# Twenty-one of the forty-one routing steps moved from VectorE to GpSimd, in the turns of the attention

## The chip, the cores and the metric

The kernel runs on one core of one Trainium2 chip. The time is that of one launch in device microseconds (us). Five queues of the core matter: TensorE (PE in the profile), VectorE (DVE), ScalarE (ACT), GpSimd (POOL) and SyncE (SP, which issues most transfers). Each works through its own list of instructions in program order, and the lists meet only at semaphores.

## What is computed

```python
xn = _layernorm(x)                       # x: 32 batches of 512 tokens, 256 channels
out = x + attention(xn) + experts(xn)    # 16 heads of 16, causal, with a slope per head

# the routing, which is what the change is about
probs = softmax(xn @ Wr)                 # 8 experts
topk_probs, topk_experts = top_k(probs, 2)
onehot = one_hot(e_flat, E)              # e_flat: both choices of every token, in order
pos = take(cumsum(onehot, axis=1) - onehot, e_flat)
keep = pos < capacity                    # 80 places for each expert in each batch
buf[e_flat, b, pos] += x_rep * keep      # a token without a place is dropped
y = relu(buf @ W1 + b1) @ W2 + b2
out_tok = y[e_flat, b, pos] * keep * p_flat
```

## The kernel before

The program has two phases. In the first, `attention_phase`, there is one **turn** for each of the 32 batches, and a turn `i` has 24 points `k` (eight pairs of heads by three units). At each point TensorE makes the row maxima of a pair that lies four pairs ahead and the scores of the present pair, VectorE reduces the maxima (`maximum`, L670), and ScalarE takes the exponential (`exps`, L885). GpSimd clears the upper triangle of `probs` (`mask`, L541), splits rows into two halves of 16 bits (`split_y`, L531 and L533, and `split_x`, L522 and L524) and refines the inverse root of the layer norm in sixteen tiny instructions (`root`, L505 to L512). Small pieces of the neighbouring batches are hung onto fixed points: products for the next batch, the layer norm of the batch after it (`statistics`, `guess`, and `scale_x` at k = 14 to 17, L639), transposes of y at k = 13 and 15 and of x at k = 21 and 23 (L952), and the projection at 17 and 19. Turns 1 to 14 run as a hardware loop; the turns from 15 on (`EARLY`) are written out one by one.

In the second phase, `expert_phase`, the experts run over blocks of 640 slots, each made of eight batches. A token's row must lie in its slot before its block is read, and for that its routing must be done. The routing works on a group `h` of eight batches at a time, four groups in all, as a chain of 41 steps in `Routing.step` on tables of 128 partitions by 32 token tiles by 8 experts (256 numbers a partition). Each step counts up the semaphore `made`, and each waits for the one before it. Step 21 reads the counts that TensorE has summed from `taken` and `before` (`Routing.count`). Between steps 1 and 2 ScalarE makes an exponential.

Groups 0 and 1 are routed beside the attention, from turns 15 and 22 on (`ROUTED_FROM`); `age` is the turn less that first turn. Groups 2 and 3 are routed in the expert phase, with a table of their own that the change leaves alone. In turns 22 to 29 GpSimd also sends the rows of group 0 to their slots (`senders.complete`, then eight indirect transfers a turn, L1336, two at a time between its other pieces).

In the program before, all 41 steps of groups 0 and 1 are on VectorE, one a point, after the maximum of that point (`between`). With k written before the colon and the step behind it, the table is `ROUTED_AT`:

```python
ROUTED_AT = ({3: 0, 7: 1, 11: 2, 12: 3, 18: 4, 20: 5, 23: 6}, {3: 7, 7: 8, 11: 9, 12: 10, 18: 11, 20: 12, 23: 13},
             {3: 14, 7: 15, 11: 16, 12: 17, 18: 18, 20: 19, 23: 20}, {18: 22, 20: 23, 23: 24},
             {3: 25, 7: 26, 11: 27, 12: 28, 18: 29, 20: 30, 23: 31},
             {3: 32, 7: 33, 11: 34, 12: 35, 18: 36, 20: 37, 23: 38}, {3: 39, 7: 40})
```

Step 21 stands in `evacuate`, at age 3 and k = 13, behind the count that TensorE makes at k = 12.

Of the kernel before, what the change touches and what calls it, by code (L numbers as in the profile page):

```python
# [31 lines left out]
E, HF = 8, 1024  # L32
# [3 lines left out]
GB = 8  # L36
GS = GB * CAP
# [54 lines left out]
def attention_phase(nc, top, x, waT, wpT, wr, w1, w2, c_krows, c_ident, c_ident32, c_maskT, c_blank, c_tri, c_erank, c_slot, c_token,  # L92
# [10 lines left out]
    with ExitStack() as ctx:  # L103
# [221 lines left out]
        def run_turns(eng, turn):  # L325
# [4 lines left out]
            for n in range(EARLY, NB - 2):  # L330
# [2 lines left out]
            turn(NB - 1, norm=False, front=False)  # L333


        ROUTED_AT = ({3: 0, 7: 1, 11: 2, 12: 3, 18: 4, 20: 5, 23: 6}, {3: 7, 7: 8, 11: 9, 12: 10, 18: 11, 20: 12, 23: 13},
# [35 lines left out]
        with nc.Block() as block:  # L372
# [124 lines left out]
            def _(pool):  # L497
# [108 lines left out]
            def _(dve):  # L606
# [184 lines left out]
                def between(i, k, norm):  # L791

                    for h, age in staged(i):
                        if k in ROUTED_AT[age]:
                            routing.step(dve, h, ROUTED_AT[age][k], None)

                    if norm:
                        if k in (5, 6, 9, 10):
                            statistics(i + 2, (5, 6, 9, 10).index(k))
                        if k == 10:  # L800
                            guess(i + 2)
                        if k in (14, 15, 16, 17):
                            scale_x(i + 2, (14, 15, 16, 17).index(k))
                    see_share(i, k)
# [370 lines left out]
class Routing:  # L1175
# [44 lines left out]
        pe.matmul(bank, self.tri[:, 1], self.before[:].rearrange(flat), start=False, stop=True, skip_group_check=True  # L1220
                  ).then_inc(self.counted, 1)

    def step(self, dve, h, n, bank):
        N, made, done = self.N, self.made, self.STEPS * h
        one, pk, t0, t1, oh = self.one, self.pk, self.t0, self.t1, self.oh
        taken, before = self.taken, self.before
        lg = self.logits[:, h * GB:(h + 1) * GB].rearrange("p b j e -> p (b j) e")

        def bc(v):
            return v.rearrange("p (n o) -> p n o", o=1).to_broadcast([P, N, E])  # L1230

        if n or h:
            dve.wait_ge(made, done + n)
        if n == 0:
            dve.tensor_reduce(one[:, 0], lg, AX.X, ALU.max).then_inc(made, 1)
        elif n == 1:
            dve.tensor_tensor(t0[:], lg, bc(one[:, 0]), ALU.subtract).then_inc(made, 1)
        elif n == 2:
            dve.wait_ge(self.exp_made, h + 1)
            dve.tensor_reduce(one[:, 1], t1[:], AX.X, ALU.add).then_inc(made, 1)  # L1240
        elif n == 3:
            dve.reciprocal(one[:, 3], one[:, 1]).then_inc(made, 1)
        elif n == 4:
            dve.tensor_tensor(t0[:], t1[:], bc(one[:, 3]), ALU.mult).then_inc(made, 1)
        elif n in (5, 11):
            dve.tensor_reduce(pk[:, n // 11], t0[:], AX.X, ALU.max).then_inc(made, 1)
        elif n in (6, 12):
            dve.tensor_tensor(t1[:], t0[:], bc(pk[:, n // 12]), ALU.is_equal).then_inc(made, 1)
        elif n in (7, 13):
            dve.wait_ge(self.landed, 3 * 16)  # L1250
            dve.tensor_tensor(t1[:], t1[:], self.erank[:].rearrange("p (o e) -> p o e", o=1).to_broadcast([P, N, E]),
                              ALU.mult).then_inc(made, 1)
        elif n in (8, 14):
            dve.tensor_reduce(one[:, 2], t1[:], AX.X, ALU.max).then_inc(made, 1)
        elif n in (9, 15):
            dve.tensor_tensor(oh[:, n // 15], t1[:], bc(one[:, 2]), ALU.is_equal).then_inc(made, 1)
        elif n == 10:
            dve.scalar_tensor_tensor(t0[:], oh[:, 0], -2.0, t0[:], ALU.mult, ALU.add).then_inc(made, 1)
        elif n == 16:
            dve.tensor_tensor(taken[:].rearrange("p b j e -> p (b j) e"), oh[:, 0], oh[:, 1], ALU.add).then_inc(made, 1)  # L1260
        elif n == 17:
            dve.memset(before[:, :, 0, :], 0.0).then_inc(made, 1)
        elif n in (18, 19, 20):
            j = n - 17
            dve.tensor_tensor(before[:, :, j, :], before[:, :, j - 1, :], taken[:, :, j - 1, :], ALU.add).then_inc(made, 1)
        elif n == 21:
            dve.wait_ge(self.counted, h + 1)
            dve.tensor_copy(t0[:], bank.rearrange("p (n e) -> p n e", e=E)).then_inc(made, 1)
        elif n == 22:
            dve.tensor_scalar(t1[:], t0[:], CAP - 0.5, None, ALU.is_lt).then_inc(made, 1)  # L1270
        elif n == 23:
            dve.tensor_tensor(t1[:], t1[:], taken[:].rearrange("p b j e -> p (b j) e"), ALU.mult).then_inc(made, 1)
        elif n == 24:
            at = t0[:].rearrange("p (b j) e -> p b j e", j=NT)
            for j in range(NT):
                last = dve.tensor_tensor(at[:, :, j], self.slot_of[:], at[:, :, j], ALU.add)
            last.then_inc(made, 1)
        elif n in (25, 31):
            dve.tensor_tensor(lg, t1[:], oh[:, n // 31], ALU.mult).then_inc(made, 1)
        elif n in (26, 32):  # L1280
            dve.tensor_reduce(one[:, 1], lg, AX.X, ALU.add).then_inc(made, 1)
        elif n in (27, 33):

            dve.tensor_scalar(one[:, 1], one[:, 1], -NOWHERE, NOWHERE + h * E * GS, ALU.mult, ALU.add).then_inc(made, 1)
        elif n in (28, 34):
            dve.tensor_tensor(lg, t0[:], oh[:, n // 34], ALU.mult).then_inc(made, 1)
        elif n in (29, 35):
            dve.tensor_reduce(one[:, 0], lg, AX.X, ALU.add).then_inc(made, 1)
# [493 lines left out]
```

## Time and profile before

| what | us |
|---|---|
| median of three runs (2439.04 to 2439.97) | 2439.32 |
| the profiled execution, its own time | 2442.71 |
| its span (first to last instruction) | 2441.0 |
| TensorE busy in the span | 2213.1 (91%) |
| VectorE busy | 1722.5 (71%) |
| ScalarE busy | 1568.9 (64%) |
| GpSimd busy | 1217.3 (50%) |

The shares are means over two phases with different limits: the attention takes the first 1.5 ms or so, the experts the rest. A stretch of the trace that holds one turn is cut here from the logits' reduction at k = 4 of the turn (L652) to the same instruction of the next, so steps at k = 3 lie at the end of the stretch before. In a row of the timeline, the idle time before an instruction and what ended it stand in brackets behind it; an instruction on VectorE that has to wait for a memory port shows the wait as a longer duration, not as idle time.

### The profile page before, as it was taken

The page shows a single profiled execution, that of the slowest core. Times are in us where ns is not written, and L with a number is a line of the kernel's source. Part 1 is how long each engine was busy: PE and PEld are TensorE (multiplying, and loading weights), DVE is VectorE, ACT ScalarE, POOL GpSimd, SP SyncE. Part 2 cuts the span into 40 slices and gives each one's busy share as a digit, 9 for nine tenths or more (in the row PEclk, how much of TensorE's full clock was granted, in tenths as well). Part 3 has the DMA queues.
Part 4 walks back from the last instruction along what each step waited for, and adds up shares of the span by engine and source line. Part 5 has one row for each costly group of instructions (what it writes and reads, how often), then busy time and mean ns, then how long its engine had stood idle before and what let it go on. Part 6 is the DMA issues. An engine that isn't in the chain of part 4 may idle for free. (4 is left out here: it accounts for less than half of the span.)

```text
span 2441.0 us, 64946 instructions
## 1 busy us (share of the span) xinstructions
PE 2213.1 (91%) x24200; PEld 1432.9 (59%) x24200; DVE 1722.5 (71%) x3222; ACT 1568.9 (64%) x2346; POOL 1217.3 (50%) x1705
## 2 busy tenths in 40 slices
PE   2799999999999999998898898599999999999996
PEld 0355555555555555454444444287887888888885
DVE  3789989989898999998989987256544434334333
ACT  1466667666666666666666667387866666666663
POOL 2235444444454344446656653168747737763323
PEclk9799999999999999999999999699999999999998
DMA  2344454444444444444554452468745644643433
GB/s 82 105 156 139 135 167 130 150 155 136 158 139 133 160 141 129 152 158 156 161 177 152 158 172 85 142 157 188 173 78 127 117 79 101 135 81 52 72 51 35
DMA packets 379905, 315.83 MB, mean 129 GB/s; under 512 B 141596, under 2 KB 359826, under 8 KB 379691
## 3 DMA queue, kind: packets, MB, share of 16 engines
q1 hardware_dynamic: 344372, 269.71, 38.1%
q0 software_dynamic: 35328, 43.33, 9.3%
q8 instruction: 136, 2.23, 0.4%
q14 instruction: 69, 0.56, 0.1%
HBM read 141.37 MB, written 162.79 MB: 125 GB/s over the span
## 5 line engine op out<-in xcount | busy, mean ns | idle before, releaser
L885 ACT ACTIVATE probs<-units,scales 128x1024 f32<-128x1024 f32 (+1 forms) x768 | 736.8, 968 | 284.0 <-PE units L1053 247.5
L670 DVE TENSOR_REDUCE maxima<-units 128x2 f32<-128x768 f32 (+3 forms) x1024 | 810.7, 817 | 90.5 <-PE units L1036 89.7
L541 POOL TENSOR_SCALAR_AFFINE_SELECT probs<-probs 128x512 f32<-128x512 f32 x512 | 315.7, 637 | 566.1 <-ACT probs L885 564.3
L1574 DVE TENSOR_TENSOR hs<-relu,hs 128x640 f16<-128x640 f32 x256 | 212.0, 828 | 444.1 <-ACT hs L1544 443.9
L1544 ACT ACTIVATE relu<-ps_h,b1s,scales 128x320 f32<-128x320 f32 x512 | 315.6, 616 | 260.5 <-PE ps_h L1636 252.8
L1636 PE MATMUL ps_h<-xb,w1s 128*128 128x320 f16 x3072 | 464.3, 301 | 11.0 <-DVE w1s L1568 7.5
L1653 PE MATMUL ps_o<-w2s,hs 128*128 128x256 f16 x3840 | 460.4, 273 | 0.0
L1653 PEld LDWEIGHTS ps_o<-w2s,hs 128*128 128x128 f16 x3840 | 375.8, 98 | 57.1
L1504 POOL DMA_INDIRECT out<-yo,meta x160 | 264.7, 1655 | 287.3 <-DVE yo L1591 245.9
L1636 PEld LDWEIGHTS ps_h<-xb,w1s 128*128 128x128 f16 x3072 | 301.5, 98 | 119.7 <-issue 9.8
L1078 PE MATMUL ps_y<-probs,v_ones 128*32 128x512 f32 (+3 forms) x4096 | 334.1, 444 | 16.1 <-DVE y_nrm L693 15.6
L1030 PE MATMUL units<-k_st,q_st 51*128 51x384 f16 (+3 forms) x2048 | 287.7, 303 | 48.0 <-ACT probs L885 42.5
L1336 POOL DMA_INDIRECT slots<-xg,row_of x256 | 274.1, 1071 | 107.9 <-issue 61.3
L1544 ACT ACTIVATE hs<-ps_h,b1s,scales 128x320 f16<-128x320 f32 x512 | 315.0, 615 | 0.0
L1053 PE MATMUL units<-q_st,k_st 53*128 53x512 f16 (+3 forms) x2048 | 276.9, 305 | 20.7 <-DVE maxima L670 10.5
L1036 PEld LDWEIGHTS units<-maskT 64*128 64x128 bf16 x4096 | 183.7, 96 | 79.7 <-issue 3.0
L937 PE MATMUL ps_m<-xT,wa 128*128 128x512 f16 x768 | 192.7, 388 | 18.6 <-DVE xT L646 11.4
L1036 PE MATMUL units<-maskT 64*128 64x64 bf16 x4096 | 203.5, 190 | 0.0
L1053 PEld LDWEIGHTS units<-q_st,k_st 53*128 53x128 f16 x2048 | 81.0, 93 | 203.9 <-issue 123.1
L1078 PEld LDWEIGHTS ps_y<-probs,v_ones 128*32 128x32 f32 x4096 | 113.3, 109 | 130.1 <-issue 92.5
L1030 PEld LDWEIGHTS units<-k_st,q_st 51*128 51x128 f16 x2048 | 99.8, 94 | 113.8 <-ACT probs L885 102.7
L858 ACT ACTIVATE qk_rows<-ps_m,scales 128x512 f16<-128x512 f32 x128 | 87.9, 687 | 118.8 <-PE ps_m L937 115.7
(144 smaller groups left out, 2296.0 us busy)
## 6 DMA issues: line engine op xcount, KB each, us to landing
qk_scratch<-qk_rows SPq DMA_DIRECT2D x128, 256.0 KB, 2.3
q_st<-qk_scratch SPq DMA_DIRECT2D x256, 96.0 KB, 2.3
k_st<-qk_scratch SPq DMA_DIRECT2D x256, 96.0 KB, 2.3
slots<-blank SPq DMA_DIRECT2D x32, 680.0 KB, 3.6
xin<-x SPq DMA_DIRECT2D x32, 512.0 KB, 4.5
xhl_scratch<-xhl SPq DMA_DIRECT2D x32, 512.0 KB, 3.0
qk_scratch<-qk_rows SPq DMA_DIRECT2D x128, 128.0 KB, 2.1
w_share<-w SPq DMA_DIRECT2D x64, 256.0 KB, 5.3
```

Source lines behind the costliest of these rows:

```text
L541: pool.affine_select(out=own, in_=own, pattern=[[0, HPG], [1, P]], compare_op=ALU.is_ge, fill=0.0, base=0, channel_multiplier=-1).then_inc ...
L670: last = dve.tensor_reduce(maxima[:, g % 2, :, at_q:at_q + 1].rearrange("p s o -> p (s o)"), units[:, M_SLOT[r], :, at:at + n], AX.X, ALU.max)
L885: act.activation(probs[:, g % 2, 2 * jj:2 * jj + 2, r * T:r * T + size], units[:, S_SLOT[r], :, 0:size], ACT.Exp, scale=sc(S_INV)).then_in ...
L1030: pe.matmul(units[:, M_SLOT[r], s, at:at + n], q_st[rows, pr, qt * P:n], k_st[rows, pr, 0:n], start=True, stop=False, skip_group_check=True)
L1036: last = pe.matmul(units[:, M_SLOT[r], s, key:key + P // 2], maskT[rows, 0, half], maskT[rows, 1, half, half * (P // 2):(half + 1) * (P // ...
L1053: last = pe.matmul(units[:, S_SLOT[r], s, at:at + size], k_st[rows, pr, kt * P:(kt + 1) * P], q_st[rows, pr, kt * P:T], start=True, stop=p ...
L1078: last = pe.matmul(ps_y[32 * j:32 * j + 32, kt * P:T], v_ones[:, kt, g * HPG + j, :], probs[:, g % 2, j, P_OFF[kt]:P_OFF[kt] + T - kt * P] ...
L1336: pool.indirect_dma_start(self.slots.bitcast(U32), bass.IndirectOffsetOnAxis(ap=self.row_of[:, k, b, j:j + 1], axis=0), self.xg[:, b % 2, ...
L1504: pool.indirect_dma_start(out_rows, bass.IndirectOffsetOnAxis(ap=meta[:, n % METAS, t, at:at + 2].bitcast(I32), axis=0), yo[:, t], None, c ...
L1544: last = act.activation(dst[:, s * HS:(s + 1) * HS], ps_h[:, u % H_BANKS, 0:HS], ACT.Relu, bias=b1s[:, e, m:m + 1], scale=sc(UP_SC))
L1636: last = pe.matmul(ps_h[:, u % H_BANKS, 0:HS], w1s[:, l, c, e, at:at + P], xb[:, n % 2, r, c, s * HS:(s + 1) * HS], start=(i == 0), stop=( ...
L1653: last = pe.matmul(ps_o[:, n % 2, t], hs[:, half, l, k, t * P:(t + 1) * P], w2s[:, r, half * MH + k, e], start=(half == 0 and k == 0 and i ...
```

## The change

The table `ROUTED_AT` of the attention is replaced by two. `VECTOR_AT` says which steps VectorE issues and at which point; `GPSIMD_AT` says which steps GpSimd issues in its own list, in two places of a turn: the first behind `split_y` and ahead of the masks of the second group of heads, the second behind the masks of the third group (and ahead of the fifth and sixth transfer, where it sends rows) and ahead of `split_x`. `step` takes the engine as an argument, and its body is otherwise the same. The routing of a group takes six turns in place of seven, and the exponential on ScalarE moves from k = 9 to k = 21 of the first turn.

```diff
-        ROUTED_AT = ({3: 0, 7: 1, 11: 2, 12: 3, 18: 4, 20: 5, 23: 6}, {3: 7, 7: 8, 11: 9, 12: 10, 18: 11, 20: 12, 23: 13},
-                     {3: 14, 7: 15, 11: 16, 12: 17, 18: 18, 20: 19, 23: 20}, {18: 22, 20: 23, 23: 24},
...
-        EXPS_AT, COUNT_AT = (0, 9), (3, 12)
+
+        VECTOR_AT = ({11: 0, 22: 2, 23: 3}, {11: 5, 12: 6, 22: 8, 23: 9}, {3: 10, 11: 11, 12: 12, 22: 14, 23: 15}, {14: 22, 23: 26},
+                     {11: 29, 12: 30, 23: 32}, {11: 35, 12: 36})
+        GPSIMD_AT = (((), (1,)), ((4,), (7,)), ((), (13,)), ((16, 17, 18, 19, 20), (23, 24, 25)),
+                     ((27, 28), (31,)), ((33, 34), (37, 38, 39, 40)))
+        EXPS_AT, COUNT_AT = (0, 21), (3, 12)
...
                     if not first:
                         split_y(i - 1)
+                    for h, age in staged(i):
+                        for n in GPSIMD_AT[age][0]:
+                            routing.step(pool, h, n, None)
                     masks(i, 1)
...
                     masks(i, 2)
+                    for h, age in staged(i):
+                        for n in GPSIMD_AT[age][1]:
+                            routing.step(pool, h, n, None)
                     if b is not None:
                         senders.scatter(pool, b, 4)
...
                     for h, age in staged(i):
-                        if k in ROUTED_AT[age]:
-                            routing.step(dve, h, ROUTED_AT[age][k], None)
+                        if k in VECTOR_AT[age]:
+                            routing.step(dve, h, VECTOR_AT[age][k], None)
...
-    def step(self, dve, h, n, bank):
+    def step(self, eng, h, n, bank):
```

The steps that move are 1, 4, 7, 13, 16 to 20, 23 to 25, 27, 28, 31, 33, 34 and 37 to 40 of each group: 24 instructions, since step 24 has four.

VectorE at the end of turn 17 (group 0, age 2, k = 17 to 21), before. `before` is the running sum over the token tiles, `c_hl` the maxima on their way to TensorE, `xs` the scaled row, `acc` the sum with the input:

```order
L683 SCALAR_TENSOR_TENSOR c_hl<-maxima,c_hl 128x2x8
L639 TENSOR_SCALAR xs<-xin,mv,rstd 128x256
L710 SCALAR_TENSOR_TENSOR acc<-ps_m,scales,x_res 128x512
L670 TENSOR_REDUCE maxima<-units 128x2 x2
L1265 TENSOR_TENSOR before<-before,taken 128x8x8
L691 RECIPROCAL y_rec<-ps_y 128x16
L693 SCALAR_TENSOR_TENSOR y_nrm<-ps_y,scales,y_rec 128x4x64
L670 TENSOR_REDUCE maxima<-units 128x2
L710 SCALAR_TENSOR_TENSOR acc<-ps_m,scales,x_res 128x512
L670 TENSOR_REDUCE maxima<-units 128x2
L1265 TENSOR_TENSOR before<-before,taken 128x8x8
```

The same place in the changed program:

```order
L690 SCALAR_TENSOR_TENSOR c_hl<-maxima,c_hl 128x2x8
L646 TENSOR_SCALAR xs<-xin,mv,rstd 128x256
L717 SCALAR_TENSOR_TENSOR acc<-ps_m,scales,x_res 128x512
L677 TENSOR_REDUCE maxima<-units 128x2 x2
L698 RECIPROCAL y_rec<-ps_y 128x16
L700 SCALAR_TENSOR_TENSOR y_nrm<-ps_y,scales,y_rec 128x4x64
L677 TENSOR_REDUCE maxima<-units 128x2
L717 SCALAR_TENSOR_TENSOR acc<-ps_m,scales,x_res 128x512
```

No routing step stands between k = 15 and k = 21 any more, in any of these turns.

GpSimd in turn 27 (group 1, age 5; it sends rows of group 0 too), from the masks of the third group of heads to those of the fourth, before:

```order
L541 AFFINE_SELECT probs<-probs 128x4x128 x4
L1336 DMA slots<-xg,row_of 20480x272 x2
L522 CAST xhl<-xs 128x4x256
L524 TENSOR_TENSOR xhl<-xs,xhl 128x4x256
L541 AFFINE_SELECT probs<-probs 128x4x128 x4
```

and in the changed program:

```order
L542 AFFINE_SELECT probs<-probs 128x4x128 x4
L1300 TENSOR_TENSOR t<-oh,pk 128x256
L1302 TENSOR_TENSOR logits<-oh,pk 128x256
L1304 TENSOR_TENSOR t<-t,logits 128x256
L1307 TENSOR_TENSOR logits<-t 128x256
L1343 DMA slots<-xg,row_of 20480x272 x2
L523 CAST xhl<-xs 128x4x256
L525 TENSOR_TENSOR xhl<-xs,xhl 128x4x256
```

Four products and sums of tables stand ahead of the transfers and of `split_x`. It is the longest group of steps in a second place. The longest in a first place is that of age 3, in turns 18 and 25, between `split_y` and the masks of the second group:

```order
L534 TENSOR_TENSOR y_hl<-y_nrm,y_hl 128x1024
L1267 TENSOR_TENSOR taken<-oh 128x256
L1269 MEMSET before 128x8x8
L1272 TENSOR_TENSOR before<-before,taken 128x8x8 x3
L542 AFFINE_SELECT probs<-probs 128x4x128 x4
L506 TENSOR_TENSOR rstd<-rstd 128x4
```

Before, these five stood in VectorE's list in the turn ahead of it, and GpSimd went from the split straight to the masks and then to the root.

## Rows read from the trace of the kernel before

**Rows 1.** The page: busy time over the span, granted TensorE clock in 40 slices.

```profile
PE 2213.1 (91%) x24200; PEld 1432.9 (59%) x24200; DVE 1722.5 (71%) x3222; ACT 1568.9 (64%) x2346; POOL 1217.3 (50%) x1705
...
PEclk9799999999999999999999999699999999999998
```

**Rows 2.** Busy time by stretch: turns 14 to 18, 20, 21, 23, 25, 27 and 29.

```profile
core 0: us, PE busy (x) PEld busy (x) DVE busy (x) ACT busy (x) POOL busy (x), PEclk, DMA share, GB/s
...
715.20:759.20 44.00, 41.86 (x544) 23.28 (x540) 40.38 (x77) 30.54 (x41) 20.42 (x38) 1.00 0.42 131
759.20:808.60 49.40, 43.51 (x552) 23.71 (x544) 44.57 (x83) 31.24 (x42) 20.66 (x38) 0.97 0.46 153
808.60:853.40 44.80, 42.04 (x552) 23.38 (x540) 41.97 (x83) 30.59 (x41) 20.61 (x38) 1.00 0.46 147
853.40:899.20 45.80, 42.02 (x551) 23.39 (x540) 42.78 (x82) 30.59 (x41) 20.68 (x38) 1.00 0.45 143
899.20:948.40 49.20, 43.80 (x554) 23.71 (x543) 43.64 (x85) 30.63 (x41) 20.61 (x38) 0.97 0.41 135
...
993.20:1039.60 46.40, 42.06 (x552) 23.38 (x540) 43.94 (x84) 30.63 (x41) 20.80 (x38) 1.00 0.45 141
1039.60:1083.70 44.10, 41.97 (x548) 23.38 (x540) 41.21 (x78) 30.54 (x41) 20.49 (x38) 1.00 0.49 153
...
1132.70:1180.10 47.40, 41.99 (x549) 23.42 (x540) 43.63 (x84) 30.71 (x41) 28.84 (x48) 1.00 0.52 163
...
1227.50:1275.30 47.80, 43.67 (x550) 23.76 (x542) 42.45 (x84) 30.51 (x41) 28.96 (x48) 0.96 0.52 164
...
1323.70:1370.90 47.20, 42.01 (x551) 23.43 (x541) 44.03 (x83) 30.61 (x41) 28.85 (x48) 1.00 0.51 161
...
1419.00:1465.70 46.70, 41.97 (x552) 23.36 (x540) 41.52 (x77) 30.70 (x41) 28.63 (x48) 1.00 0.44 145
```

**Rows 3.** Timeline of DVE, turns 17 and 18; the tile `oh`: count, minimum, median, maximum.

```profile
881.10 1.68 DVE L1265 TENSOR_TENSOR before<-before,taken 128x64 bf16<-128x64 bf16 x1
...
929.69 1.78 DVE L1270 TENSOR_SCALAR t<-t 128x256 f32<-128x256 f32 x1
...
L1286 DVE TENSOR_TENSOR logits<-t,oh x8: 412/418/432, 965.3 to 1932.1; 128x256 f32<-128x256 f32 x8
```

**Rows 4.** Timeline of PE: its longest waits in turns 15 to 20.

```profile
763.43 0.39 PE L1053 MATMUL units<-q_st,k_st 53*128 53x512 f16 x2 [1.84 <-DMA q_st<-c_rows]
...
792.75 1.71 PE L1078 MATMUL ps_y<-probs,v_ones 128*32 128x512 f32 x16 [1.67 <-DVE y_nrm L693]
...
916.57 0.39 PE L1053 MATMUL units<-q_st,k_st 53*128 53x384 f16 x4 [1.70 <-DVE t L1268]
...
1023.72 1.71 PE L1078 MATMUL ps_y<-probs,v_ones 128*32 128x512 f32 x16 [1.43 <-DVE y_nrm L693]
```

**Rows 5.** POOL in turn 17, and the means of two forms.

```profile
L533 POOL TENSOR_TENSOR y_hl<-y_nrm,y_hl 128x1024 f16<-128x1024 f32 x32 | 68.6, 2143 | 10.2 <-issue 7.6
...
L505 POOL TENSOR_TENSOR rstd<-rstd 128x4 f32<-128x4 f32 x128 | 25.5, 199 | 30.3 <-issue 17.2 <-DVE rstd L630 3.1
...
865.79 1.81 POOL L541 TENSOR_SCALAR_AFFINE_SELECT probs<-probs 128x512 f32<-128x512 f32 x3 [1.69 <-ACT probs L885]
...
879.48 1.04 POOL L522 CAST xhl<-xs 128x1024 f16<-128x1024 f32 x1 [1.54 <-DVE xs L639]
880.60 2.12 POOL L524 TENSOR_TENSOR xhl<-xs,xhl 128x1024 f16<-128x1024 f32 x1
```

**Rows 6.** DVE, POOL and PE in turn 24, which sends rows.

```profile
1201.46 0.41 DVE L639 TENSOR_SCALAR xs<-xin,mv,rstd 128x256 f32<-128x256 f32 x1 [1.63 <-POOL rstd L512]
...
1204.51 2.01 DVE L639 TENSOR_SCALAR xs<-xin,mv,rstd 128x256 f32<-128x256 f32 x1
...
1204.55 2.45 POOL L541 TENSOR_SCALAR_AFFINE_SELECT probs<-probs 128x512 f32<-128x512 f32 x4
...
1209.42 1.07 POOL L522 CAST xhl<-xs 128x1024 f16<-128x1024 f32 x1
...
1213.69 0.62 PE L952 MATMUL ps_m<-ident,xhl 128*128 128x128 f16 x8
```

More of the change, by code:

```diff
@@ L345, in staged @@
                 return []
-            return [(h, i - first) for h, first in enumerate(ROUTED_FROM) if 0 <= i - first < len(ROUTED_AT)]
+            return [(h, i - first) for h, first in enumerate(ROUTED_FROM) if 0 <= i - first < len(VECTOR_AT)]
         def sent(i):
@@ L1232, in step @@
         if n or h:
-            dve.wait_ge(made, done + n)
+            eng.wait_ge(made, done + n)
         if n == 0:
-            dve.tensor_reduce(one[:, 0], lg, AX.X, ALU.max).then_inc(made, 1)
+            eng.tensor_reduce(one[:, 0], lg, AX.X, ALU.max).then_inc(made, 1)
         elif n == 1:
-            dve.tensor_tensor(t0[:], lg, bc(one[:, 0]), ALU.subtract).then_inc(made, 1)
+            eng.tensor_tensor(t0[:], lg, bc(one[:, 0]), ALU.subtract).then_inc(made, 1)
         elif n == 2:
-            dve.wait_ge(self.exp_made, h + 1)
@@ L1240, in step @@
-            dve.tensor_reduce(one[:, 1], t1[:], AX.X, ALU.add).then_inc(made, 1)
+            eng.wait_ge(self.exp_made, h + 1)
+            eng.tensor_reduce(one[:, 1], t1[:], AX.X, ALU.add).then_inc(made, 1)
         elif n == 3:
-            dve.reciprocal(one[:, 3], one[:, 1]).then_inc(made, 1)
+            eng.reciprocal(one[:, 3], one[:, 1]).then_inc(made, 1)
         elif n == 4:
-            dve.tensor_tensor(t0[:], t1[:], bc(one[:, 3]), ALU.mult).then_inc(made, 1)
+            eng.tensor_tensor(t0[:], t1[:], bc(one[:, 3]), ALU.mult).then_inc(made, 1)
@@ L1245, in step @@
         elif n in (5, 11):
[L1246 removed]
+            eng.tensor_reduce(pk[:, n // 11], t0[:], AX.X, ALU.max).then_inc(made, 1)
         elif n in (6, 12):
[L1248 removed]
+            eng.tensor_tensor(t1[:], t0[:], bc(pk[:, n // 12]), ALU.is_equal).then_inc(made, 1)
         elif n in (7, 13):
[L1250 to L1251 removed]
+            eng.wait_ge(self.landed, 3 * 16)
@@ L1252, in step @@
+            eng.tensor_tensor(t1[:], t1[:], self.erank[:].rearrange("p (o e) -> p o e", o=1).to_broadcast([P, N, E]),
                               ALU.mult).then_inc(made, 1)
         elif n in (8, 14):
-            dve.tensor_reduce(one[:, 2], t1[:], AX.X, ALU.max).then_inc(made, 1)
+            eng.tensor_reduce(one[:, 2], t1[:], AX.X, ALU.max).then_inc(made, 1)
         elif n in (9, 15):
-            dve.tensor_tensor(oh[:, n // 15], t1[:], bc(one[:, 2]), ALU.is_equal).then_inc(made, 1)
+            eng.tensor_tensor(oh[:, n // 15], t1[:], bc(one[:, 2]), ALU.is_equal).then_inc(made, 1)
@@ L1257, in step @@
         elif n == 10:
-            dve.scalar_tensor_tensor(t0[:], oh[:, 0], -2.0, t0[:], ALU.mult, ALU.add).then_inc(made, 1)
+            eng.scalar_tensor_tensor(t0[:], oh[:, 0], -2.0, t0[:], ALU.mult, ALU.add).then_inc(made, 1)
         elif n == 16:
-            dve.tensor_tensor(taken[:].rearrange("p b j e -> p (b j) e"), oh[:, 0], oh[:, 1], ALU.add).then_inc(made, 1)
+            eng.tensor_tensor(taken[:].rearrange("p b j e -> p (b j) e"), oh[:, 0], oh[:, 1], ALU.add).then_inc(made, 1)
@@ L1261, in step @@
         elif n == 17:
-            dve.memset(before[:, :, 0, :], 0.0).then_inc(made, 1)
+            eng.memset(before[:, :, 0, :], 0.0).then_inc(made, 1)
         elif n in (18, 19, 20):
             j = n - 17
-            dve.tensor_tensor(before[:, :, j, :], before[:, :, j - 1, :], taken[:, :, j - 1, :], ALU.add).then_inc(made, 1)
+            eng.tensor_tensor(before[:, :, j, :], before[:, :, j - 1, :], taken[:, :, j - 1, :], ALU.add).then_inc(made, 1)
         elif n == 21:
-            dve.wait_ge(self.counted, h + 1)
@@ L1268, in step @@
-            dve.tensor_copy(t0[:], bank.rearrange("p (n e) -> p n e", e=E)).then_inc(made, 1)
+            eng.wait_ge(self.counted, h + 1)
+            eng.tensor_copy(t0[:], bank.rearrange("p (n e) -> p n e", e=E)).then_inc(made, 1)
         elif n == 22:
-            dve.tensor_scalar(t1[:], t0[:], CAP - 0.5, None, ALU.is_lt).then_inc(made, 1)
+            eng.tensor_scalar(t1[:], t0[:], CAP - 0.5, None, ALU.is_lt).then_inc(made, 1)
         elif n == 23:
-            dve.tensor_tensor(t1[:], t1[:], taken[:].rearrange("p b j e -> p (b j) e"), ALU.mult).then_inc(made, 1)
+            eng.tensor_tensor(t1[:], t1[:], taken[:].rearrange("p b j e -> p (b j) e"), ALU.mult).then_inc(made, 1)
@@ L1275, in step @@
             for j in range(NT):
-                last = dve.tensor_tensor(at[:, :, j], self.slot_of[:], at[:, :, j], ALU.add)
+                last = eng.tensor_tensor(at[:, :, j], self.slot_of[:], at[:, :, j], ALU.add)
             last.then_inc(made, 1)
         elif n in (25, 31):
-            dve.tensor_tensor(lg, t1[:], oh[:, n // 31], ALU.mult).then_inc(made, 1)
+            eng.tensor_tensor(lg, t1[:], oh[:, n // 31], ALU.mult).then_inc(made, 1)
         elif n in (26, 32):
-            dve.tensor_reduce(one[:, 1], lg, AX.X, ALU.add).then_inc(made, 1)
+            eng.tensor_reduce(one[:, 1], lg, AX.X, ALU.add).then_inc(made, 1)
         elif n in (27, 33):
-            dve.tensor_scalar(one[:, 1], one[:, 1], -NOWHERE, NOWHERE + h * E * GS, ALU.mult, ALU.add).then_inc(made, 1)
+            eng.tensor_scalar(one[:, 1], one[:, 1], -NOWHERE, NOWHERE + h * E * GS, ALU.mult, ALU.add).then_inc(made, 1)
         elif n in (28, 34):
-            dve.tensor_tensor(lg, t0[:], oh[:, n // 34], ALU.mult).then_inc(made, 1)
+            eng.tensor_tensor(lg, t0[:], oh[:, n // 34], ALU.mult).then_inc(made, 1)
         elif n in (29, 35):
-            dve.tensor_reduce(one[:, 0], lg, AX.X, ALU.add).then_inc(made, 1)
+            eng.tensor_reduce(one[:, 0], lg, AX.X, ALU.add).then_inc(made, 1)
         elif n in (30, 36):
-            dve.tensor_tensor(self.row_of[:, n // 36, h * GB:(h + 1) * GB].rearrange("p b j -> p (b j)"), one[:, 0],
+            eng.tensor_tensor(self.row_of[:, n // 36, h * GB:(h + 1) * GB].rearrange("p b j -> p (b j)"), one[:, 0],
                               one[:, 1], ALU.add).then_inc(made, 1)
         elif n == 37:
-            dve.tensor_tensor(t0[:], oh[:, 0], bc(pk[:, 0]), ALU.mult).then_inc(made, 1)
+            eng.tensor_tensor(t0[:], oh[:, 0], bc(pk[:, 0]), ALU.mult).then_inc(made, 1)
         elif n == 38:
-            dve.tensor_tensor(lg, oh[:, 1], bc(pk[:, 1]), ALU.mult).then_inc(made, 1)
+            eng.tensor_tensor(lg, oh[:, 1], bc(pk[:, 1]), ALU.mult).then_inc(made, 1)
         elif n == 39:
-            dve.tensor_tensor(t0[:], t0[:], lg, ALU.add).then_inc(made, 1)
+            eng.tensor_tensor(t0[:], t0[:], lg, ALU.add).then_inc(made, 1)
         else:
-            dve.tensor_tensor(lg, t0[:], t1[:], ALU.mult).then_inc(made, 1)
+            eng.tensor_tensor(lg, t0[:], t1[:], ALU.mult).then_inc(made, 1)
 class Senders:
```

2 rows, old and new, of the table ROUTED_AT are left out of this document.

## The prediction

> **What bounds the kernel now.** I read the page first, then a table of busy time with one turn in each stretch, then the timeline of VectorE, TensorE and GpSimd inside single turns. The page gives VectorE 71% and GpSimd 50% of the span [rows 1], but the change touches only turns 15 to 27 of the attention, some 600 us, so the shares of the whole say little. In the table a turn without routing, 14, takes 44.0 us with VectorE busy 40.38; turn 21, with two steps, takes 44.1 with 41.21; 16, with eight, 44.8 with 41.97; 17 takes 45.8 with 42.78 and 20 takes 46.4 with 43.94 [rows 2]. So up to some 41 us VectorE's load costs nothing, since TensorE and ScalarE with their hand-overs need 44.0 anyway; above that a turn is VectorE's load and 2.4 to 3.0 us, and each microsecond on VectorE is nearly one in the turn. GpSimd is busy 20 to 21 us of such a turn. From turn 22 on it sends rows too, and is busy 28.6 to 29.0; such a turn takes 46.7 without routing (29) and 47.4 with it (23) [rows 2].
>
> The routing costs more than its length because of where it stands. `before<-before,taken` reads 64 numbers and took 1.68 us, a compare of 256 numbers 1.78 us, while a product of two tables takes 0.41 at least and 0.42 in the median [rows 3]. The first ran into GpSimd's second half of `split_x` (880.60, 2.12 us long [rows 5]), and ended where that ended. TensorE then sat idle for the normalised rows behind it: 1.67 us in turn 15 and 1.43 in turn 20 are the first and last of four such gaps, in turns 15, 17, 18 and 20, all at k = 18 to 20 [rows 4]. Two other gaps have nothing to do with the engine of a step: 1.84 us for a transfer in turn 15, and 1.70 us for the copy of the counts in turn 18 [rows 4]. Right behind each of these two the granted clock fell to its half for a few microseconds: turns 15, 18 and 25 show a mean of 0.96 to 0.97, and 1.5 us more of TensorE's time (43.51 against 42.04) [rows 2].
>
> **What VectorE loses.** 24 instructions a group leave it: 14 on whole tables, 10 small. A whole one holds its queue for about 0.35 us (0.41 less the overlap with the next), a small one for 0.1: 14 x 0.35 + 10 x 0.1 = 5.9 us. In group 0 the four blocked steps stood at k = 18: 4, 18, 22 and 36. Two go to GpSimd, and 22 and 36 to k = 14 and 12, where GpSimd works on the root in pieces of 0.2 us [rows 5], so 1.3 to 1.5 us of each block goes: some 12 us of VectorE's time in group 0, 6 to 8 in group 1.
>
> **What that is worth, turn by turn.** The floor is 44.0 [rows 2]. Turn 15 (49.4) keeps the transfer's gap and the slow clock, and loses 1.67 of gap and about 0.5 of load: 2.2. Turn 16 goes from 44.8 to the floor: 0.8; turn 19, with as many steps and no block, is taken as the same. Turn 17: 1.8. Turn 21: 0.1. Turn 18 (49.2) keeps the count's gap and loses the block of step 22, 1.5 with some 0.3 of load; turn 20 (46.4) could lose 2.4. Sum for group 0 before any cost: 2.2 + 0.8 + 0.8 + 1.8 + 0.1 + 1.8 + 2.4 = 9.9 us.
>
> In group 1 GpSimd is late: VectorE waits 1.63 us at k = 14 for the root [rows 6], and a load taken off VectorE ahead of that point only lengthens the wait. The whole routing is worth 0.7 a turn there (47.4 against 46.7 [rows 2]); with half the steps gone I take 0.5 for each of turns 22, 23, 24 and 26, and 0.3 for 25 and 27: 2.6 us. Gross gain 12.5.
>
> **What GpSimd pays.** No row shows it on a table of 256. The nearest: two inputs of 4 numbers take 0.20, two of 1024 take 2.14 [rows 5]. These are the bounds; a straight line between them, 0.20 + 252 x 1.9 ns, gives 0.68, which I take, and 0.76 with the semaphore between dependent steps. 64 numbers: 0.32.
>
> First place. GpSimd has 1.69 us idle inside the masks of the second group, waiting for an exponential [rows 5]. One step (age 1) and a small one with a whole one (ages 4 and 5, about 1.0) go into it. Age 3 is 0.76 + 0.18 + 3 x 0.40 = 2.1, so 0.4 too much, and the root moves by that. In turn 18 VectorE comes late by the count's gap anyway: nothing. In turn 25 the root is what VectorE waits for: 0.4. TensorE's count at k = 12 stands some 3 us behind; nothing.
>
> Second place. The steps stand ahead of `split_x`, whose start waits 1.54 us for `xs` [rows 5]; one step fits. Behind them are the transposes of x, the masks of the fourth group, and in group 1 the transfers. In turn 24 the high half ends at 1209.42 + 1.07, and TensorE needs it at 1213.69: 3.2 us of slack [rows 6]. Age 5 there, turn 27, puts in 4 x 0.76 = 3.0: just covered, I take 0.2. Age 3 is 2 x 0.76 + 4 x 0.32 = 2.8.
>
> The port. A `xs` of 0.41 us took 2.01 while four masks ran back to back for 2.45, and ended within them [rows 6]. So a VectorE instruction that works only between SBUF tiles can be held by GpSimd; maxima, which read PSUM, are not. At k = 17 the two `c_hl` and the last `xs` stand where the second place runs on in ages 3 and 5: at worst 0.7 each and 1.2 for step 24, at best nothing. I take 1.0 in each of turns 18, 20, 25 and 27: 4 us. With 0.4 + 0.2 for the waits above, the cost is 4.6.
>
> The SBUF page of the Trainium skill (Terms, "shared port pair") calls this an exclusive lock, held for the full instruction, in which the loser fully blocks. The 2.01 us agree with it. By that rule alone, each of the three instructions at k = 17 would lose a whole GpSimd instruction, which is the second rival below.
>
> The GPSIMD Engine Reference of the Trainium skill (section 4.1, Engine selection) speaks against the change: elementwise work belongs on VectorE, as GpSimd is about twice as slow for two inputs. An estimate from it, twice the 0.41 of rows 3, is 0.82 a table; turn 27 would then cost 0.4 more and the rest would stay hidden, so the sum would be 0.4 us worse.
>
> **Sum.** 12.5 - 4.6 = 7.9, with the exponential's move on ScalarE at nothing (that engine is busy 31 of 44 us [rows 2]; where it were not idle, it would cost its own length once a group): 2442.7 - 7.9 = 2434.8. That execution lay 3.4 over the median of the runs (2442.71 against 2439.32), so the forecast is 2431.4 us. The expert phase is unchanged and starts that much earlier.
>
> **Rivals.** *The port takes it back.* At k = 17 all three instructions are held, 2.6 us a turn for 4 turns, 10.4 in place of 4.0: 2431.4 + 6.4 = 2437.8. For it: the 2.01. Against: dependent steps leave pauses, in which VectorE can get in.
>
> *The clock.* The turns end at other times, and more gaps of 1.4 to 1.8 us are followed by the half clock. Turn 20's gap of 1.43 was not, as its clock of 1.00 shows; turn 18's 1.70 was [rows 2, 4]. Three stretches more at 1.5 each: 2435.9. As many may go, so I count on an equal number.
>
> *Slower: GpSimd's price.* If a table costs GpSimd nearer 2.14 than 0.68, its list becomes the bound. First places then exceed the 1.69 of slack by 0.6, 2.0, 0.9 and 0.9 in ages 1, 3, 4 and 5 (some 7 over both groups), and second places push `split_x` past TensorE: turn 27 by 4 x 2.2 - 3.2 = 5.6, turn 25 by 2.6, turn 20 by about 3. That is 18 us against a gain of 8: 2431.4 + 18 = 2449.4. It decides from some 1.4 us a table on. Against it: one-input work of 512 numbers takes 0.6 (each of the three masks in 1.81 [rows 5]).
>
> *Nothing moves.* If TensorE and ScalarE are the floor of turns 16 to 20 higher than 44.0, only the four gaps go; that is still 5 to 6 us gross and lands with the port's case.
>
> **How the numbers follow.** Forecast with its own spread (2424 to 2434.4): 0.64. Port or nothing, near 2438: 0.16. Clock, near 2436: 0.12. Slower, near 2449: 0.08. A run of this kernel can be told from no change from about 0.2%, 4.9 us: faster is below 2434.4, slower above 2444.2. So faster 0.64, same 0.28, slower 0.08. The range: down to 2424.4, if the port costs nothing and two stretches of slow clock fewer occur (-4.0 and -3.0); up to 2440, past the port's case and the clock's. It leaves out the slower rival and the tails.
>
> **What the profile would show.** VectorE's routing steps all at 0.4 or less, and no wait of TensorE for `y_nrm` over 1 us in turns 15 to 20. Tables on GpSimd at 0.6 to 0.9. Turns 16, 17 and 19 near 44.0, turn 20 near 45, turn 18 near 48.5; turns 23 and 24 near 47.0. `xs` at k = 17 of turns 18, 20, 25 and 27 longer than 0.41. The forecast is wrong if tables on GpSimd take over 1.4, if the root's wait at k = 14 grows in turns other than 25, or if turns 16 and 17 stay above 44.5.

## The result, and the profile after

The changed kernel takes 0.9982 of the time of the kernel before, with a 95% interval of 0.9974 to 0.9990 (medians of 20 runs each: 2438.97 and 2443.37 us; the single runs of each kernel spread over 10 to 12 us). That is 4.4 us faster, 0.18%. The forecast was 7.9 us, 0.32%. The sign was right, the size was not: the gain is below the 0.2% from which on the forecast would have called the kernel faster.

The profiled execution took 2435.73 us with a span of 2434.0, 7.0 under the span before, so this one profile flatters the change. The page, with the lines that answer to [rows 1]:

```profile
PE 2206.5 (91%) x24200; PEld 1430.5 (59%) x24200; DVE 1705.1 (70%) x3174; ACT 1569.8 (64%) x2346; POOL 1240.3 (51%) x1753
...
PEclk9899999999999999999999999699999999999998
```

VectorE gave up 48 instructions and 17.4 us (1722.5 to 1705.1), GpSimd took them over for 23.0 (1217.3 to 1240.3). The same stretches as in [rows 2], by the same cut at k = 4 (stretch from and to: its length, then each engine's busy time, the granted clock, and transfers); turn 24 stands here too:

```profile
core 0: us, PE busy (x) PEld busy (x) DVE busy (x) ACT busy (x) POOL busy (x), PEclk, DMA share, GB/s
...
758.80:804.70 45.90, 42.01 (x552) 23.31 (x540) 41.08 (x80) 31.24 (x42) 21.02 (x39) 1.00 0.51 167
804.70:849.60 44.90, 41.96 (x552) 23.31 (x540) 41.77 (x81) 30.56 (x41) 22.01 (x40) 1.00 0.45 147
849.60:894.50 44.90, 41.94 (x550) 23.28 (x540) 41.31 (x80) 30.57 (x41) 21.29 (x39) 1.00 0.45 147
894.50:941.70 47.20, 43.43 (x552) 23.82 (x544) 41.39 (x79) 30.57 (x41) 24.60 (x49) 0.96 0.43 140
...
986.40:1031.00 44.60, 42.01 (x548) 23.31 (x540) 40.84 (x79) 30.60 (x41) 24.13 (x44) 1.00 0.46 147
...
1122.90:1170.70 47.80, 41.98 (x550) 23.44 (x542) 43.73 (x81) 30.91 (x41) 30.27 (x50) 1.00 0.51 162
1170.70:1218.70 48.00, 41.99 (x552) 23.36 (x542) 43.41 (x80) 30.74 (x41) 29.50 (x49) 1.00 0.51 163
1218.70:1266.90 48.20, 43.50 (x554) 23.88 (x542) 42.06 (x80) 30.83 (x41) 32.98 (x59) 0.96 0.51 163
...
1314.50:1362.20 47.70, 41.90 (x549) 23.35 (x540) 42.80 (x78) 30.67 (x41) 32.37 (x54) 1.00 0.50 162
...
1408.90:1457.00 48.10, 43.43 (x548) 23.89 (x540) 41.50 (x76) 30.76 (x41) 28.62 (x48) 0.96 0.44 146
```

These are turns 15 to 18, 20, 23, 24, 25, 27 and 29. Turns 15 to 21 together took 324.5 us before and take 316.1 now. Turns 22 to 29 took 381.9 and take 382.1, although VectorE has less to do in them. Even that is kind to the change. In some turns the granted clock of TensorE falls to its lower level, 1.2 in place of 2.4 GHz, for a stretch of 3.4 us (seldom 6.8), and TensorE's work in the turn takes some 1.5 us more (43.5 against 42.0). Before, four such stretches of half clock fell into turns 22 to 29, now only two did. Turns at full clock in both got longer, 23 from 47.4 to 47.8, 24 from 47.4 to 48.0 and 27 from 47.2 to 47.7. The half clock that stood in turn 15 before did not come either, though TensorE's wait for the transfer there was 1.81 us against 1.84: that is some 1.5 of the 3.5 us by which turn 15 got shorter. What lies outside these turns moved too (all before turn 15 by 0.4 us down, all after turn 29 by 1.7 up), in parts of the program that are the same.

Turn 24 shows what holds the later turns. VectorE, GpSimd and TensorE in it, the rows that answer to [rows 6]:

```profile
1192.28 0.41 DVE L646 TENSOR_SCALAR xs<-xin,mv,rstd 128x256 f32<-128x256 f32 x1 [1.52 <-POOL rstd L513]
...
1195.33 2.63 DVE L646 TENSOR_SCALAR xs<-xin,mv,rstd 128x256 f32<-128x256 f32 x1
...
1195.36 2.39 POOL L542 TENSOR_SCALAR_AFFINE_SELECT probs<-probs 128x512 f32<-128x512 f32 x4
1197.72 0.81 POOL L1258 TENSOR_TENSOR t<-t,erank 128x256 f32<-128x256 f32 x1
...
1199.15 0.39 PE L1060 MATMUL units<-q_st,k_st 53*128 53x384 f16 x4 [1.47 <-DVE maxima L677]
```

VectorE's wait for the root at k = 14 is about as before in this turn (1.52 against 1.63). But the `xs` of k = 16, which starts 0.03 us ahead of the four masks as it did before (0.04), now takes 2.63 us in place of 2.01, where one that nothing holds takes 0.41. TensorE waits 1.47 for the maximum behind it, where it waited 0.84 before:

```profile
1207.71 0.39 PE L1053 MATMUL units<-q_st,k_st 53*128 53x384 f16 x4 [0.84 <-DVE maxima L670]
```

Five turns show it (22, 23, 24, 26 and 27, with 2.59 to 2.63); in turns 28 and 29, which have no steps, `xs` takes 2.00 and 2.02.

### The profile page after: what moved, and what is told of

It reads as the page before. It is cut to its first block and busy times, and to the rows that moved or that the text cites. A ratio compares the mean times of both kernels' runs of the same rounds, so it can differ in the third digit from the quotient of the medians.

```text
span 2434.0 us, 64946 instructions
## 1 busy us (share of the span) xinstructions
PE 2206.5 (91%) x24200; PEld 1430.5 (59%) x24200; DVE 1705.1 (70%) x3174; ACT 1569.8 (64%) x2346; POOL 1240.3 (51%) x1753
## 5 line engine op out<-in xcount | busy, mean ns | idle before, releaser
L1551 ACT ACTIVATE hs<-ps_h,b1s,scales 128x320 f16<-128x320 f32 x512 | 315.1, 615 | 0.0
```

Of the source, the lines that this page charges most:

```text
L1551: last = act.activation(dst[:, s * HS:(s + 1) * HS], ps_h[:, u % H_BANKS, 0:HS], ACT.Relu, bias=b1s[:, e, m:m + 1], scale=sc(UP_SC))
```

## Experiments

The theories. **P**: a table of GpSimd queued directly behind the masks lets `xs` in one instruction later, and that is what group 1 pays. **Q**, its rival: GpSimd is merely busier. **G**: in group 0 the gain is the position of the steps, away from k = 18. **L**, its rival: it is the lighter VectorE. Each ratio below is to the kernel before, run beside it on the same chip.

### The steps behind the transfers

```diff
                     masks(i, 2)
-                    for h, age in staged(i):
-                        for n in GPSIMD_AT[age][1]:
-                            routing.step(pool, h, n, None)
                     if b is not None:
                         senders.scatter(pool, b, 4)
                         senders.scatter(pool, b, 5)
+                    for h, age in staged(i):
+                        for n in GPSIMD_AT[age][1]:
+                            routing.step(pool, h, n, None)
                     if norm:
                         split_x(i + 2)
```

> The changed kernel with the steps of the second place behind the fifth and sixth transfer, directly ahead of split_x; turns 15 to 20 have no transfers, so there it is the same program. Theory P (place): a table of GpSimd queued directly behind the four masks keeps VectorE's xs at k = 16 from getting in ahead of the last mask, so xs is held 2.6 us in place of 2.0 and TensorE waits 1.45 in place of 0.84 in turns 22 to 24, 26 and 27. Then xs goes back to 2.0 here, each of these turns loses 0.6 us, and the kernel is 3 us faster than the changed one (ratio to before near 0.997). Rival Q (a late GpSimd): what costs is that GpSimd has more to do in those turns, wherever it stands; then xs may change but the turns stay at 47.6 to 48.1 and the time does not move.

Measured: ratio 0.9975 (0.9962 to 0.9988), 0.07% or 1.7 us better than the change, where 3 were expected; the intervals do not tell the two apart. VectorE in turn 24 of this kernel:

```profile
1199.07 2.01 DVE L646 TENSOR_SCALAR xs<-xin,mv,rstd 128x256 f32<-128x256 f32 x1
```

`xs` is back at 2.01 to 2.02, here and in the other four turns, as P says. TensorE's longest wait for a maximum in turn 23 is 0.8. Of the five turns 22, 26 and 27 are at full clock in both profiles: 47.3, 47.0 and 46.7, against 48.1, 47.6 and 47.7 in the changed kernel. GpSimd has the same work in both, so Q falls for the hold and for these turns; for the time of the whole kernel the runs leave it open. The profile as a whole was no faster (span 2435.0), since turns 23, 24, 28 and 29 had a stretch of half clock each.

### One product that nobody reads

The kernel before, with this behind the masks of turns 22 to 27:

```diff
+                    if isinstance(i, int) and 22 <= i < 28:
+                        pool.wait_ge(idle_made, i - 21)
+                        pool.tensor_tensor(idle[:, 1], idle[:, 0], idle[:, 0], ALU.mult
+                                           ).then_inc(idle_made, 1)
```

> The kernel before, all routing on VectorE, with one product of two tables of zeros added on GpSimd directly behind the masks of the third group in turns 22 to 27; nobody reads it. It is additional work, nothing is left out. Theory P: this product alone makes the hold of xs at k = 16 go from 2.0 to 2.6 in turns 22 to 24, 26 and 27, and TensorE's wait from 0.84 to 1.45; so 3 us of gaps, more where the clock falls behind them: slower than before by 2 to 7 us (ratio 1.001 to 1.003). Rival Q (the hold comes from the changed phase between VectorE and GpSimd, now that VectorE has less to do): xs stays at 2.0 and the time is that of before.

Measured: ratio 1.0008 (0.9997 to 1.0019). VectorE and GpSimd in turn 24:

```profile
1208.06 2.59 DVE L646 TENSOR_SCALAR xs<-xin,mv,rstd 128x256 f32<-128x256 f32 x1
...
1208.11 2.39 POOL L543 TENSOR_SCALAR_AFFINE_SELECT probs<-probs 128x512 f32<-128x512 f32 x4
1210.47 0.65 POOL L593 TENSOR_TENSOR idle<-idle 128x256 f32<-128x256 f32 x1
```

```profile
1211.85 0.39 PE L1060 MATMUL units<-q_st,k_st 53*128 53x384 f16 x4 [1.43 <-DVE maxima L677]
```

All routing is on VectorE here, and `xs` takes 2.59 to 2.60 and TensorE waits 1.43, in each of the five turns. One product of 0.65 us behind the masks is enough: P is shown for the hold and for TensorE's wait. The turns at full clock in both profiles, 23, 24 and 27, take 48.0, 48.3 and 47.8 in place of 47.4, 47.4 and 47.2. The price in the time of the whole, 0.08% or 2.0 us, is a little under what was expected, and the interval just includes none.

### Each group alone

> Group 0 shared as in the changed kernel, group 1 all on VectorE as before. Theory P: the sharing pays in group 0 alone (8 us in turns 15 to 21) and costs 2 us in group 1, clock aside; so this kernel is the fastest of the four, near 8 us under before (ratio 0.9967), and its xs at k = 16 of turns 22 to 28 are held 2.0. Rival (both groups gain, the profile of the changed kernel was taken with unlucky clocks in group 1): it is slower than the changed kernel by 1 to 3 us.

> Group 0 all on VectorE as before, group 1 shared as in the changed kernel. Theory P: slower than before by 1 to 3 us (ratio 1.0004 to 1.0012), with xs held 2.6 in turns 22 to 24, 26 and 27 and these turns at 47.6 to 48.1 against 47.2 to 47.4. Rival (group 1 gains too): 1 to 3 us faster than before.

Measured: group 0 alone shared, ratio 0.9972 (0.9960 to 0.9983); group 1 alone, 1.0013 (1.0001 to 1.0026). Sharing pays 0.28% in group 0 and costs 0.13% in group 1, and the two add up to a gain of 0.15%, near the 0.18% of the change. The second interval nearly reaches none, so the loss of 3.2 us in group 1 is less certain than the gain in group 0; five holds of 0.6 us more are 3.0. The first is as fast as anything with the transfers in their old places. In its profile, turns 15 to 21 take 317.6 and turns 22 to 29 take 381.9. In the profile of the second, turns 22 to 29 take 392.9, with half clock in six of the eight turns; but that execution, 2454.48 us, is the slowest of its twelve (median 2447.13). Its turn 23:

```profile
1136.80:1186.20 49.40, 43.53 (x552) 24.01 (x544) 44.03 (x82) 30.79 (x41) 30.25 (x50) 0.97 0.50 158
```

That the longer hold makes the clock fall more often is not shown. Of the fifteen turns with it in the three profiles that have it (the change, group 1 alone, the idle product), the clock fell right behind TensorE's waits at that place in four, all in this one long execution. Of the same five turns in the five other profiles with the transfers in their old places, where `xs` takes 2.0, it fell there in ten of 25. So the extra hold costs 0.6 us a turn; a stretch of half clock costs some 1.5 in a turn with either.

### No step on GpSimd, other points

```diff
-        ROUTED_AT = ({3: 0, 7: 1, 11: 2, 12: 3, 18: 4, 20: 5, 23: 6}, {3: 7, 7: 8, 11: 9, 12: 10, 18: 11, 20: 12, 23: 13},
+        ROUTED_AT = ({3: 0, 7: 1, 11: 2, 12: 3, 20: 4, 22: 5, 23: 6}, {3: 7, 7: 8, 11: 9, 12: 10, 20: 11, 22: 12, 23: 13},
```

and so in every turn: what stood at 18 stands at 20, what stood at 20 at 22.

> The kernel before, all steps on VectorE; only the steps at k = 18 and 20 stand at k = 20 and 22. Theory G (position): the gain in turns 15, 17, 18 and 20 is the end of the instructions that wait for GpSimd's split_x at k = 18. Then the four gaps of 1.4 to 1.7 us go here too, some 5 to 6 us of the 8.4 that turns 15 to 21 lost, and the ratio is 0.997 to 0.998 without any step on GpSimd. Rival L (load): the gain is the lighter VectorE; then the ratio stays above 0.999.

Measured: ratio 0.9973 (0.9963 to 0.9983), the same as with group 0 shared, and all of it by the order in VectorE's own list. Turns 15 to 21 take 317.9 us against 317.6 with the sharing and 324.5 before. Turn 17 of this kernel, and of the one that shares group 0 alone:

```profile
853.60:898.00 44.40, 42.04 (x552) 23.32 (x543) 41.39 (x83) 30.67 (x41) 20.66 (x38) 1.00 0.47 148
```

```profile
852.20:897.20 45.00, 42.04 (x552) 23.34 (x544) 41.43 (x81) 30.69 (x41) 21.29 (x39) 1.00 0.46 146
```

VectorE is busy 41.4 us in both, since an instruction that waits for the port counts as busy and those waits are gone from both, and the turn that shares nothing is the shorter; turns 15, 18, 20 and 21 are some 0.3 longer each, and the sum is even. G stands for group 0, L falls there: 24 instructions fewer on VectorE bought nothing that twelve steps moved within its list would not.

### The steps behind the split

> The changed kernel with the steps of the second place behind split_x, and the transfers where they were. Theory P: xs at k = 16 back at 2.0, c_hl at k = 17 at 0.17 in all turns, turn 20 at 44.1 to 44.6; 3 to 5 us under the changed kernel, as with the steps behind the transfers. Rival: the masks of the fourth group come late behind the steps and the next turn pays.

Measured: ratio 0.9970 (0.9958 to 0.9982), `xs` at 2.00 to 2.02, turn 20 at 44.3. As good as behind the transfers. The next turns do not pay (21 takes 43.9, as in the change), so the rival falls.

### The transfers behind the root

The rows of turn 24 show a second cost, which stands in the kernel before too. VectorE waits 1.5 us for the root, which GpSimd reaches behind two transfers, and behind two more transfers the four masks run without a pause (2.39 us for the four).

```diff
                     masks(i, 1)
-                    if b is not None:
-                        senders.scatter(pool, b, 0)
-                        senders.scatter(pool, b, 1)
...
                     if norm:
                         root(i + 2)
                     if b is not None:
+                        senders.scatter(pool, b, 0)
+                        senders.scatter(pool, b, 1)
+                    masks(i, 2)
+                    if b is not None:
                         senders.scatter(pool, b, 2)
                         senders.scatter(pool, b, 3)
-                    masks(i, 2)
```

> The changed kernel with three moves on GpSimd: the transfers 1 and 2 of a turn stand behind the root, the transfers 3 and 4 behind the masks of the third group, and the steps of the second place behind split_x. Theory: in turns 22 to 29 the root no longer comes late (the wait of 1.5 at k = 14 goes) and the four masks are no longer one run in front of xs at k = 16 (its hold falls under 1.3, the waits of 0.84 and 1.47 shrink); each of eight turns goes from 47.5 to 45.5 or less: 12 to 20 us under the changed kernel, ratio to before near 0.991. Rival: split_x now comes late behind four transfers, TensorE waits at k = 21 for the high half and the turns stay at 47.

> All routing on VectorE with the steps of k = 18 and 20 at k = 20 and 22, and the transfers of GpSimd moved as in the run beside it. It tells what the sharing is worth once neither the split nor the late root is in the way: VectorE then has all 24 instructions a group (5.9 us) more. Theory L: once GpSimd does not gate, VectorE does, and this kernel is 3 to 6 us slower than the shared one. Rival G (position is all): within 2 us of it.

> The kernel before with its own table, all steps on VectorE and four of them at k = 18 where GpSimd holds them, and only the transfers moved behind the root and the masks. Theory: the two places are independent, so this gives the whole of turns 22 to 29 (12 to 14 us) and nothing in 15 to 21 (324 us); ratio to before near 0.9945. Rival: steps at k = 18 are now held by the later split_x in turns 22 to 27 too, and half of it is lost there (ratio near 0.997).

| kernel | ratio (95%) | turns 15 to 21 | turns 22 to 29 |
|---|---|---|---|
| before | 1 | 324.5 | 381.9 |
| the change | 0.9982 (0.9974 to 0.9990) | 316.1 | 382.1 |
| VectorE alone, other points | 0.9973 (0.9963 to 0.9983) | 317.9 | 381.6 |
| before, transfers moved | 0.9947 (0.9935 to 0.9960) | 324.9 | 368.2 |
| VectorE alone, other points, transfers moved | 0.9918 (0.9904 to 0.9932) | 318.0 | 367.9 |
| shared, steps behind the split, transfers moved | 0.9911 (0.9896 to 0.9926) | 317.3 | 367.3 |
| the last, tables changed (below) | 0.9900 (0.9883 to 0.9917) | 315.1 | 366.7 |

The order of GpSimd's own work is worth 13 us by the ratio, three times the change, and the two places add up: 0.53 and 0.27% alone, 0.82% together. In the turns of the profile it is 13.7, of which some 6 are four stretches of half clock that do not occur. With the transfers moved there are two such stretches in turns 22 to 29 of four profiles together; with the transfers in their old places each profile has two to six turns with one. VectorE's wait for the root at k = 14, 1.3 to 2.0 us in seven of the eight turns before, is gone in all eight. Turn 23 before took 47.4; with the transfers moved alone, and then with the work shared and its steps behind the split:

```profile
1131.60:1178.00 46.40, 42.04 (x548) 23.49 (x540) 43.73 (x83) 30.69 (x41) 29.32 (x48) 1.00 0.54 169
```

```profile
1126.70:1171.70 45.00, 41.95 (x549) 23.30 (x541) 41.86 (x81) 30.61 (x41) 30.28 (x50) 1.00 0.54 172
```

The kernel without sharing, with its steps at the other points and the transfers moved, has 45.0 in this turn too. `xs` at k = 16 of turn 24 is 0.3 us longer than its own 0.41 in the shared kernel:

```profile
1195.42 0.70 DVE L646 TENSOR_SCALAR xs<-xin,mv,rstd 128x256 f32<-128x256 f32 x1
```

The rival, a late `split_x`, did not decide, though TensorE waits 1.2 and 1.3 us late in turns 25 and 27, where the steps are many. The shared kernel and the one without sharing lie 0.07% or 1.7 us apart, each with an interval of 0.15% to either side. By the profiles sharing is 0.7 us ahead in turns 15 to 21 and 2.2 in turns 23 to 29 (318.7 against 320.9), and 1.6 behind in turn 22, where it had a stretch of half clock. That is inside the 2 us of G and below the 3 to 6 of L; a small gain of sharing in group 1, once GpSimd is out of the way, is not excluded, and the runs do not settle it.

The profile showed one fault of the shared kernel, in turn 22. ScalarE's list:

```profile
1112.12 0.51 ACT L1219 ACTIVATE t<-t,scales 128x256 f32<-128x256 f32 x1 [4.60 <-POOL t L1244]
```

and TensorE's:

```profile
1113.68 0.28 PE L1037 MATMUL units<-k_st,q_st 51*128 51x256 f16 x2 [3.31 <-ACT probs L892]
```

Step 1 stood behind `split_x`, ScalarE waited 4.60 us for it with the routing's exponential, and the attention's own exponential stood behind that in ScalarE's list. So a last version:

```diff
+        VECTOR_AT = (({3: 0, 22: 2, 23: 3}, {18: 5, 20: 6, 22: 8, 23: 9}, {3: 10, 18: 11, 20: 12, 22: 14, 23: 15}, {14: 22, 23: 26},
+                      {18: 29, 20: 30, 23: 32}, {18: 35, 20: 36}),
+                     ({3: 0, 22: 2, 23: 3}, {11: 5, 12: 6, 22: 8, 23: 9}, {3: 10, 11: 11, 12: 12, 22: 14, 23: 15}, {14: 22, 23: 26},
+                      {11: 29, 12: 30, 23: 32}, {11: 35, 12: 36}))
+        GPSIMD_AT = (((1,), ()), ((4,), (7,)), ((), (13,)), ((16, 17, 18, 19, 20), (23, 24, 25)),
+                     ((27, 28), (31,)), ((33, 34), (37, 38, 39, 40)))
```

> The shared kernel with the transfers behind the root, with two changes of tables. In both groups step 0 goes to k = 3 and step 1 to the first place, since TensorE waited 3.3 us in turn 22 for the routing's exponential, which waited for step 1 behind split_x. In group 0 the VectorE steps at k = 11 and 12 go to k = 18 and 20. Theory G (position): steps at k = 11 and 12 push the normalised rows of k = 13, for which TensorE waits 0.4 in turns 16 and 17 of the changed kernel; so turns 16 and 17 fall from 44.9 to 44.1 to 44.4 and turn 22 from 48.6 to 45.5: 4 to 6 us under the kernel without these changes, ratio to before near 0.989. Rival L: turns 16 and 17 stay at 44.9, since VectorE carries the same load, and only turn 22 moves.

Measured: ratio 0.9900 (0.9883 to 0.9917), the fastest, though its interval overlaps that of the one before it. Turns 16 and 17 fell from 44.9 to 44.5, a part of what G expected: TensorE's waits there of 0.48 for a maximum and 0.38 for the rows of k = 13 are gone, so the steps at k = 11 and 12 did push them. Turn 18 had no stretch of half clock here (45.9 against 47.1), so some 1.5 of the 2.2 us by which turns 15 to 21 got shorter are the clock's. Turn 22 is at 47.7, not 45.5: the exponential's wait is gone, but a transfer of `c_rows` made TensorE wait 1.7 us there, with half clock behind it. No run tells whether that is chance.

## Why the prediction was half right

- **The four gaps of k = 18 to 20 go.** Right. TensorE has no wait of over 1 us for `y_nrm` in turns 15 to 20, and the routing steps left on VectorE take 0.54 or less. The block of step 22 went from 1.78 to 0.28.
- **GpSimd's price of a table**, 0.68 by the line between 0.20 and 2.14: right. The whole tables took 0.62 to 0.86, and the slower rival, which needed 1.4, is out. Those 0.86 lie within 0.05 of the 0.82 that the estimate from the Trainium skill's GPSIMD Engine Reference (section 4.1) gave. They are three tables, each beside VectorE's `acc`; the others took 0.62 to 0.81.
- **Group 0, 7.9 of net gain with turns 18 and 20's costs.** 8.4 in the profile of the change and 6.9 where turn 15 kept its half clock, so right in size. That was in part luck, as two errors partly cancel: turns 16, 17 and 19 together gave 1.1 us in place of 3.4, and turns 18 and 20 gave 3.8 in place of 2.2, since the port cost little there. "Each microsecond on VectorE is nearly one in the turn" failed: turns 16 and 17 stayed at 44.9, which the forecast had named as its own disproof, and the run without sharing gains as much. The load from which the floor of 44.0 was read grew together with what mattered, the steps at k = 18 and at k = 11 and 12.
- **Group 1, a gain of 2.6 against costs of 2.6 with the port.** This is the step that failed. Measured alone it is a loss of 0.13%, 3.2 us by that ratio. The term that was wrong is the port's. It was put at k = 17 of four turns with 1.0 each; there the three instructions together lost 0.06, 0.32, 0.25 and 0.48 in turns 18, 20, 25 and 27, 1.1 in place of 4. It was due at k = 16 of five turns, 0.6 each, 3.0 together, for which the sum had no term. The prediction had the row of 2.01 us in hand [rows 6] and read it as a price for what stands beside the steps, but did not ask why `xs` got in before the last mask, and what a step queued there would do to that. It also took the 2.01 to agree with a lock held for one instruction, though they outlast three masks of 0.6. VectorE's wait for the root at k = 14 grew too, from 1.70 to 1.96 us in turn 22 and from 1.34 to 1.61 in turn 27, which the forecast had named as a sign of being wrong.
- **The clock, as many stretches as before.** Open. The profile of the change had only three such stretches in turns 15 to 29 where the one before had six, some 4.5 of its 7.0 us, and the 20 runs are the measure. The gap that the steps lengthen is one that the half clock can follow, but the profiles with the longer gap do not have more of them, the one long execution with group 1 alone left aside.
- **The exponential at k = 21 costs nothing.** Right as changed, since step 1 stood ahead of `split_x`; the 3.31 us of the moved version show how little was between.

## What to carry to other kernels

Before work is moved to an idle engine, move it within its own engine, away from the point where it is held: here that alone gave the whole gain. Where two engines take turns at a memory port, look at what directly follows a run of instructions on the one, not at how full it is: here one more behind the run held the other engine 0.6 us more. And read the order of the helper's own work: transfers that nobody waits for stood ahead of a root and of masks that everybody waits for, and that was worth three times the change.

## What the runs showed of the hardware

In turns 22, 23, 24, 26 and 27 `xs`, which works only between SBUF tiles, started 0.03 to 0.05 us ahead of a run of four masks on GpSimd and got in only ahead of the last instruction of the run. With the four masks alone it took 2.00 to 2.02 us and ended 0.2 into the fourth; with a table behind them it took 2.59 to 2.63 and ended 0.2 into the table. The first held in the kernel before, the second in the change and with the idle product. The SBUF page of the Trainium skill (Terms, "shared port pair") has the lock held for the full instruction; here `xs` stayed out over a run of them, and the measurement decides. That GpSimd has the next instruction in hand when it finishes one would explain it; the runs show the timing, not the reason.

The rule is not complete. With the transfers moved, `xs` starts later, inside the masks, and in turn 28 of the shared kernel it took 1.28 us and ended 0.15 behind the end of the fourth mask, so it did not get in ahead of the last:

```profile
1377.77 2.41 POOL L542 TENSOR_SCALAR_AFFINE_SELECT probs<-probs 128x512 f32<-128x512 f32 x4
...
1379.05 1.28 DVE L646 TENSOR_SCALAR xs<-xin,mv,rstd 128x256 f32<-128x256 f32 x1
```

In turn 27 of the change three more tables follow the first, each waiting for the one before, and `xs` still got in at the first (2.60). A semaphore wait between two instructions may be what ends the run; that is one turn, and no run tests it.
